# A decoder on one core: TensorE takes the attention blocks in twos

## The diff under test

On TensorE the score matmuls of blocks `c` and `c + 1` are issued in a row at each even `c`; nothing is issued at an odd `c` but what hangs on its number. The value matmuls of two earlier blocks follow them, at even `c` alone: the groups of value matmuls per eight blocks go from seven to four. On ScalarE the exponential of blocks 1 and 9 moves ahead of the copy of the finished outputs. The orders on VectorE, GpSimd and SyncE stay.

```diff
-        WEIGHED = (((-1, 2),), ((-1, 3),), (), ((0, 0), (0, 1)), ((0, 2),), ((0, 3),), ((1, 0),), ((1, 1),))
+        WEIGHED = (((-1, 2), (-1, 3)), (), ((0, 0), (0, 1)), (), ((0, 2), (0, 3)), (), ((1, 0), (1, 1)), ())
...
                         at = NB * s + c
+                        if seq_on(n):
+                            exp_bank(n, c)
                         if at == 1 and group_on(i - 1):
                             copy_o(2 * i - 1)
                         if at == 9 and group_on(i):
                             copy_o(2 * i)
-                        if seq_on(n):
-                            exp_bank(n, c)
...
                         at = NB * s + c
-                        if seq_on(m):
-                            scores(m, c, extra_m)
-                        if seq_on(n):
-                            scores_t(n, c, extra_n)
-                        for j in range(HB):
-                            if seq_on(m):
-                                scores_head(m, c, j, extra_m)
-                            if seq_on(n):
-                                scores_t_head(n, c, j, extra_n)
+                        if c % 2 == 0:
+                            for cc in (c, c + 1):
+                                if seq_on(m):
+                                    scores(m, cc, extra_m)
+                                if seq_on(n):
+                                    scores_t(n, cc, extra_n)
+                                for j in range(HB):
+                                    if seq_on(m):
+                                        scores_head(m, cc, j, extra_m)
+                                    if seq_on(n):
+                                        scores_t_head(n, cc, j, extra_n)
 
                         for u, cu in WEIGHED[at % 8]:
                             if seq_on(2 * (n // 2) + u):
```

## The computation

```python
# attention 0: self, each head with its own slope over the distance of two tokens
logits = jnp.einsum('bhqd,bhkd->bhqk', q, k) / SCALE
logits = logits - alpha[:, None, None] * dist[None]
attn = jax.nn.softmax(logits, axis=-1)
out = jnp.einsum('bhqk,bhkd->bhqd', attn, v)
out = out.transpose(0, 2, 1, 3).reshape(B, T, D) @ out_w.T + out_b
...
# attentions 1 (self, causal) and 2 (keys and values from the context)
scores = jnp.einsum('bhqe,bhke->bhqk', q, k) * scale
if causal:
    scores = jnp.where(mask, scores, jnp.finfo(scores.dtype).min)
w = jax.nn.softmax(scores, axis=-1)
out = jnp.einsum('bhqk,bhke->bhqe', w, v)
...
# attention 3: self, plain
energy = jnp.einsum('bqhd,bkhd->bhqk', q, k) / jnp.sqrt(jnp.float32(e))
attn = jax.nn.softmax(energy, axis=-1)
out = jnp.einsum('bhqk,bkhd->bqhd', attn, v).reshape(b, s, e)
```

## Baseline

| what | value |
|---|---|
| median of three runs | 1262.65 us |
| the profiled execution's own time | 1263.71 us |
| its span in the profile | 1261.9 us |
| TensorE busy (matmuls) | 1011.7 us, 80% |
| VectorE busy | 798.4 us, 63% |
| ScalarE busy | 711.8 us, 56% |
| GpSimd busy | 624.8 us, 50% |
| granted TensorE clock, mean | 0.882 |

### Its profile

How to read it: one execution, slowest core, us unless ns; L and a number is a source line. 1 busy time by engine, 2 the same in 40 slices (tenths; PEclk the granted TensorE clock), 3 DMA queues, 4 the chain that set the end, 5 groups by cost and what they waited for, 6 DMA issues and landing times. The chain is left out here.

```text
span 1261.9 us, 36623 instructions
## 1 busy us (share of the span) xinstructions
PE 1011.7 (80%) x12121; PEld 671.3 (53%) x12207; DVE 798.4 (63%) x2100; ACT 711.8 (56%) x1501; POOL 624.8 (50%) x724
## 2 busy tenths in 40 slices
PE   1699998999999999999553993799993532299996
PEld 0345554554445445555442992456552322199996
DVE  6488888875655557777552661677765646066664
ACT  3256655666665567777212992388772210189896
POOL 5534433443343234541255884655503177478786
PEclk9589999999999999999755996599997655599998
DMA  4422321232123234421451432333201272244353
GB/s 109 102 62 62 90 53 53 65 88 57 52 74 92 69 81 110 108 75 38 107 151 50 65 47 76 105 93 103 83 26 45 74 213 90 61 61 63 58 69 38
DMA packets 144938, 98.36 MB, mean 78 GB/s; under 512 B 22482, under 2 KB 141346, under 8 KB 144784
## 3 DMA queue, kind: packets, MB, share of 16 engines
q1 hardware_dynamic: 119824, 83.14, 24.4%
q0 software_dynamic: 19920, 11.36, 6.5%
q10 hardware_dynamic: 5040, 1.85, 0.6%
HBM read 27.64 MB, written 19.98 MB: 38 GB/s over the span
## 5 line engine op out<-in xcount | busy, mean ns | idle before, releaser
L349 DVE TENSOR_REDUCE attn_mx<-attn_ps_s 128x4 f32<-128x512 f32 x512 | 343.9, 685 | 145.5 <-PE attn_ps_s L554 143.9
L463 ACT ACTIVATE attn_pt<-attn_ps_t 128x512 f32<-128x512 f32 x512 | 302.6, 597 | 163.4 <-PE attn_ps_t L578 123.7
L554 PE MATMUL attn_ps_s<-kst,qst 62*128 62x128 bf16 x2048 | 208.4, 225 | 17.3 <-issue 4.5
L554 PEld LDWEIGHTS attn_ps_s<-kst,qst 62*128 62x128 bf16 x2048 | 118.3, 96 | 177.2 <-issue 122.8
L594 PE MATMUL attn_ps_o<-attn_pt,v 128*32 128x128 f32 x4096 | 204.8, 284 | 0.2
L578 PE MATMUL attn_ps_t<-qst,kst 64*128 64x128 bf16 x2048 | 202.7, 219 | 1.0 <-ACT attn_pt L463 1.0
L1139 ACT ACTIVATE ffn_hid<-ffn_ps_h,ffn_W 128x128 f32<-128x128 f32 x468 | 135.5, 368 | 45.1 <-PE ffn_ps_h L1083 35.0
L1020 POOL DMA_INDIRECT out<-ffn_yb,ffn_xb x78 | 122.8, 1574 | 41.7 <-issue 41.4
L273 POOL TENSOR_SCALAR attn_mneg<-attn_mx 128x32 f32<-128x32 f32 x64 | 18.9, 296 | 222.9 <-DVE attn_mx L349 222.9
L1083 PE MATMUL ffn_ps_h<-ffn_xT,ffn_w 128*128 128x128 f32 x936 | 127.4, 280 | 0.4 <-DVE ffn_w L1318 0.4
L1091 PE MATMUL ffn_ps_y<-ffn_w,ffn_hid 128*128 128x128 f32 x936 | 125.4, 277 | 1.0 <-ACT ffn_w L1142 0.9
(11 more groups left out here) (203 smaller groups left out, 1700.3 us busy)
## 6 DMA issues: line engine op xcount, KB each, us to landing
qst<-attn_qp SPq DMA_DIRECT2D x192, 128.0 KB, 2.4
kst<-attn_kp SPq DMA_DIRECT2D x192, 128.0 KB, 2.5
ffn_xb<-rows SPq DMA_DIRECT2D x117, 65.0 KB
ffn_W<-in_F_w SPq DMA_DIRECT2D x2, 2048.0 KB, 10.4
ffn_W<-in_F_w SPq DMA_DIRECT2D x16, 256.0 KB, 5.2
X<-in_x SPq DMA_DIRECT2D x8, 256.0 KB, 6.6
qst<-attn_mpT SPq DMA_DIRECT2D x128, 8.0 KB
attn_xn<-in_ctx SPq DMA_DIRECT2D x8, 256.0 KB, 2.9
```

Source lines behind the costliest of these rows:

```text
L349: dve.tensor_reduce(mx[:, m // 2 % 2, at:at + HB], ps_s[:, c % 2, :].rearrange("q (h k) -> q h k", h=HB), AX.X, ALU.max).then_inc(s_max, 1)
L463: nc.scalar.activation(pt[:, c, :], ps_t[:, c % 2, :], ACT.Exp).then_inc(p_ready, 1)
L554: op = pe.matmul(ps_s[:, c % 2, j * P:(j + 1) * P], qst[rows, slot, h, s * P:(s + 1) * P], kst[rows, slot, h, s * P:(s + 1) * P], start=ex ...
```

## A guess before measuring

TensorE was taken to set the pace in plain attention (busy 79.28 of 80 us). +0.35 us in 16 plain, +1.0 in eight masked, +0.3 in eight sloped groups made +16, cut to +10: 1273 us, range 1242 to 1292.

## Timing with the edit

Slower: a run takes 1.7% more time than it did.

| kernel | median, us | runs | ratio to the kernel before (95% interval) |
|---|---|---|---|
| before | 1263.39 | 1262.24 to 1264.39 | |
| blocks in twos | 1284.59 | 1283.01 to 1286.47 | 1.0172 (1.0152 to 1.0193) |

The change makes the kernel 21.2 us slower. The profiled span went from 1261.9 to 1283.5 us.

What follows compares the result with a forecast made beforehand.

Steps and rivals of the forecast that it cites:

- The direction: Whole kernel: slower with chance 0.52, faster 0.35, within 0.2% 0.13.
- Savings by fewer changes of form: TensorE, score to value matmuls and back: 0.21 us saved per merged pair, 1.26 us a plain group, half where masked.
- The wait at block 14 of a plain group: TensorE idles about 1.2 us for a maximum behind VectorE's normalisation; cost about 1.0 us a group.
- The copy of the maxima: Block 2: VectorE's copy and a maximum follow the transposes, against one score block; cost about 0.6 us.
- A plain group as a whole: Each of 16 plain groups: waits of 1.6 us minus savings of 1.26, so +0.35 us.
- Masked groups: Each of eight masked groups: waits of 1.6 us minus savings of 0.63, so about +1.0 us.
- Sloped groups: Each of eight sloped groups: VectorE has twice the work a block; +0.3 us taken.
- The cut from +16 to +10: Whole kernel: the sum of +16 us lowered to +10 because waits overlap with ones already there.
- The strongest other way: VectorE waits vanish in waits TensorE already has, 25 us of savings are kept: 1237 us; faster had chance 0.35.

## Looking back

### Why the prediction had the direction and missed the size

The prediction was 1273 us, slower by 10, with a range from 1242 to 1292; the kernel took 1284.59 us, slower by 21.2 (1.0172 of the time before, interval 1.0152 to 1.0193): inside the range, but twice the loss that was forecast. The direction had a chance of 0.52 and rested on terms of which several were wrong.

**The main cause was foreseen for one of its two places, and is shown.** VectorE runs its program in a fixed order. At blocks 4 and 14 of each group of sixteen it normalises finished outputs, and for that it needs four transposes of TensorE. The change issues these transposes after the score blocks of two numbers instead of one, while VectorE still takes the normalisation between the row maxima of the pair's two score blocks. So the second maximum comes late, and the next pair's second score block, which needs it, waits: 1.18 us behind block 14 of a plain group (third and fourth attention, neither mask nor slope), where TensorE before had two score blocks and two value blocks to do. VectorE's own waits for these transposes rose from 26.7 to 73.6 us. With the two normalisations alone moved behind the second maximum, the paired kernel took 1240.84 us, 0.9836 (0.9798 to 0.9874) of the kernel before. The same move in the unpaired kernel gave 1262.82 us, 0.9998 (0.9975 to 1.0022). So the loss needs both, the pairing and this order: without either of them it is gone. ScalarE's part of the change, put into the kernel before by itself, cost nothing (1259.32 us, 0.9975, interval 0.9941 to 1.0009).

**The normalisation of block 4: in no term of the sum, and it cost more than a third of what the two normalisations cost.** The prediction charged the late normalisation at block 14 alone, though the transposes on which it read the 2.11 us of that wait were those of block 4. With the normalisation of block 14 alone moved the paired kernel took 1256.11 us (0.996, interval 0.9937 to 0.9983); with that of block 4 moved as well, the 1240.84 us above. By the groups, block 4 costs 0.83 us in a sloped group (first attention), 0.43 in a plain one and nothing in a masked one (second attention).

**Savings by fewer changes of form (from the 64x128 tiles of the score matmuls to the 128x32 of the value matmuls and back), forecast 1.26 us a plain group: real, and larger, but mostly waited away.** Without the waits that the trace shows, a plain group holds 16.4 us of TensorE's time in the paired kernel (18.49 less waits of 1.18, 0.66 and 0.28) and 17.9 before (18.08 less 0.14): about 1.6 us saved. What reaches the group's time with the normalisations later in both kernels is 0.62 us (17.88 to 17.26), since TensorE still stands 0.38 us at block 1 and 0.65 us at block 5 for exponentials and maxima of the pair before, where the unpaired kernel shows no wait. In masked groups the forecast was half, 0.63 us; the same two kernels differ by 0.99 (25.48 to 24.49). The change of form itself is as the trace of before has it: 0.14 us from the start of the last score matmul to that of the first value matmul, where score matmuls of a kind start 0.055 us apart. In the Trainium skill, "TensorEngine Tiling (Array Packing)", section Tiling Modes, a change of the tiling mode drains TensorE; the trace agrees with that as far as these gaps go.

**The wait at block 14 of a plain group, forecast 1.2 us: right, 1.18.** Taken away, it gave 0.80 us, since a wait of 0.38 us for an exponential stood behind it.

**The copy of the maxima, forecast 0.6 us a plain group: the size was right (0.66), the cause only half of it.** With the copies alone moved, a plain group stayed at 18.49 us. TensorE then waited the same 0.66 us for an exponential behind ScalarE's copy of the keys. The wait has two ends that fall together, and only one was seen.

**A plain group as a whole, forecast +0.35 us: +0.41 in the third attention, and that is luck.** The saving was about 0.3 us larger than forecast and the waits, which went from 0.14 to 2.12 us where 1.6 more were forecast, about 0.4 larger.

**Masked groups, forecast +1.0 us each: wrong in sign, -0.17.** Their mask matmuls stand in the gap as well, and 0.75 us of wait remain behind block 14; moving the normalisations and the copies of the maxima takes off 0.98 us (25.31 to 24.33), not 1.6. And the savings were larger than the half that was assumed. The attention got 1.5 us faster instead of 8 slower. One such wait, in the timeline of the paired kernel:

```profile
333.37 0.39 PE L547 MATMUL attn_ps_s<-mask_qk,ident 128*128 128x512 bf16 x1 [0.75 <-DVE attn_mx L349]
```

**Sloped groups, forecast +0.3 us each: the step that failed most, +1.2.** The prediction noted that VectorE has twice the work a block there and put a small number on it without a sum. By the trace it is 1.6 times the work: 21.7 us of the 24.8 us of a sloped group, against 13.5 of 18.1 in a plain one. That leaves VectorE little room to make up an idle moment. In the paired kernel it idles 0.75 us at block 14 and 1.30 us at block 4 for the transposes, before none and 0.26: 1.79 us more. Moving the normalisations took 1.81 us off (26.02 to 24.21), so nearly all of it had been lost; what pairing saves there (24.98 to 24.21 with the normalisations later in both kernels) hid part of that. The one group in which the masks are made ready took 3.2 us more (28.0 to 31.3); with the normalisations later it stayed at 31.3, and the cause is open. In all the attention took 11.4 us more, against 2.4 forecast.

**The cut from +16 to +10 "because waits overlap with ones already there": no row bore it, and the total does not show it.** The four attentions together took 17.7 us more. That is near the uncut sum by luck: the sloped attention was 9.0 us above its term, the masked one 9.5 below, the plain ones 2.3 above. The rest of the 21.6 us by which the spans differ lies outside the attentions, where the sum had nothing: 2.7 us of it between the third and the fourth, with the cause open.

**The strongest other way, 1237 us: that is what the pairing gives when VectorE's order follows it.** With the normalisations and the copies of the maxima both later the kernel took 1236.62 us (0.979, interval 0.9763 to 0.9816). That the number is the same is luck: the 1237 us assumed that the waits vanish and the forecast savings stay, while here the savings were larger and 1.03 us of waits stayed in a plain group.

### What to carry to other kernels

When work is regrouped on one engine, every other engine's fixed order has to be read against the new one: ask of each instruction that waits for the regrouped engine what now stands behind it, and move it past the first thing that the regrouped engine will want next. Do it at every place of the order: here the same instruction stood at two, and one was left out of the sum. Price such a wait by the engine that has the least room in that stretch: here 1.79 us of new idle time on a nearly full VectorE gave back 1.81 us when it was taken away, while taking away a 1.18 us wait of TensorE gave back 0.80 and a 0.66 us wait nothing, as another wait ended at nearly the same time. In the Trainium skill, "Perfetto Trace Analysis", section Optimization Strategy, one looks for the gaps of the engine to be sped up and for the instruction that updates the semaphore it waits on; the trace agrees with this for the 1.18 us gap, and the 0.66 us gap, which kept its length under another name, shows that the instruction that comes second to last has to be read too.

### What was not expected of the hardware

The first exponential starts 64.9 to 72.3 us into the span in the eight profiles, also where nothing ahead of it was changed (72.2 us in the kernel before, 65.0 us in the same kernel with VectorE's normalisations one block later). The cause is open. So single spans compare badly to within some 7 us here; the length of a group is the steadier measure, as most groups in the middle of an attention agree to 0.02 us within one profile.
